# A four-stage transformer block on one core: POOL's products and sums, DVE's row work, filler matmuls and one zero-fill store moved to other places

## The chip, the cores and the metric

The kernel runs on one NeuronCore of a Trainium2 chip. The metric is the device time of one execution in microseconds (us). Each engine (PE matmul, DVE vector, ACT scalar, POOL GpSimd, SP for DMA issue) runs its own list of instructions in order, and they meet only at semaphores.

## The reference

Sixteen sequences of 64 rows of 256 numbers pass through four residual stages. In short:

```python
x = x + tanh(g_xattn[0]) * attention(layernorm(x), mask, ctx)      # 32 heads of 8, rope, plus a second softmax over ctx
x = x + tanh(g_ffn[0])  * top1_of_8(layernorm(x), wg, W, b)        # 8 experts of 256x256, computed for all rows, one kept
x = x + tanh(g_xattn[1]) * wkv(w, u, k=layernorm(x), v=ctx)        # a recurrence over the 64 rows, k and v as inputs
x = x + tanh(g_ffn[1])  * top2_of_8(layernorm(x), w1, w2, w3)      # silu(x w1) * (x w3), then w2, integer softmax weights

def wkv_step(p, q, o, kt, vt):                                     # per channel, along the rows
    no = max(o, u + kt);  A, E = exp(o - no), exp(u + kt - no)
    y = (A * p + E * vt) / (A * q + E)
    no2 = max(w + o, kt); A2, E2 = exp(w + o - no2), exp(kt - no2)
    return A2 * p + E2 * vt, A2 * q + E2, no2, y
```

## The kernel before

The 1024 rows are eight tiles of 128 rows (two sequences each). Tile t runs through the first three stages in a software pipeline: while tile t is in attention, tile t-1 is in the first expert stage and its wkv, and tile t-2 is finishing wkv and being stored. `over_tiles` writes this for each engine as `first` (tile 0), tile 1, a hardware loop over tiles 2 to 5, tile 6, and `last` (tile 7). After that comes the last expert stage, 23 slots of 128 gathered rows. No scheduler is at work: the order on each engine is the order in which the functions stand, and `after(engine, semaphore, tile, per, n)` is a wait for the n-th signal of a tile.

The names that matter:

- `row_scores(t, units)` on PE computes eight score blocks of tile t without exact masking, and `maxima(t, units)` on DVE takes their maxima, straight from the PSUM banks `bank_s`. They alternate, two banks deep. Blocks 0 to 3 of tile t+1 are computed at the end of tile t.
- `heads(u)` on DVE (L1107 to L1114) divides the attention output `Oc` and leaves `ao` (semaphore `ao_in`). PE's `turn_heads` transposes it, ACT copies it (`aoT`), PE's `output` multiplies it by wo, and DVE's `residual1` adds it. Layer norm 1 and the expert stage hang on that.
- wkv of tile u: `wkv_max`, `wkv_diff`, `wkv_clamps` on DVE, `decay` on ACT (three exponentials, `dec_exp` 1 to 3: `EX`, and the two halves of `VE`), `wkv_products` on POOL (L355, `VE` times ctx), `wkv_den` and `wkv_num` on DVE (scans, L1180 and L1186), `wkv_sums` on POOL (L363, L368), then the inverse and the output on DVE in the next tile.
- `ctx_of` (L505) and `mask_of` (L509) are POOL copies; `mask_low` (L1082) is DVE's second part of the mask, needed by the first `row_scores` block of a tile.
- `fill` (L1817) and `constant_products` (L1839) are matmuls on constants whose result nobody reads; each takes a place of 512 columns.
- SP issues, per tile, `high_rows` (L438, two copies of 512 KB from `Qx` to `Q2`) and `shift_rows` (L424, two small copies). All four raise `m_row`, and `low_and_shift` on PE (L1791) waits for them at the first score of the tile. In tile 0 SP also stores a block of zeros from `ys0`, which DVE sets in the midst of its tile 0 (`zr`).

Of the kernel before, what the change touches and what calls it, by code (L numbers as in the profile page):

```python
# [16 lines left out]
P = 128  # L17
# [49 lines left out]
def build(nc, A, out, H4):  # L67
# [16 lines left out]
    with ctx:  # L84
# [264 lines left out]
        def wkv_products(eng, u):  # L349

            v = CT[:, :, bass.ts(u, P)]
            for i in range(2):
                after(eng, dec_exp, u, 3, 2 + i)
                eng.sem_inc(held, 1)
                eng.tensor_tensor(VE[:, i, 0, :, :].rearrange("p (c b) s -> p c (b s)", c=KT),  # L355
                                  VE[:, i, 1, :, :].rearrange("p (c b) s -> p c (b s)", c=KT), v,
                                  ALU.mult).then_inc(ev_in, 1)
# [28 lines left out]
        def _(sp):  # L386
# [39 lines left out]

            def store(u, par):
                after(sp, x3_in, u, 1, 1)
                sp.dma_start(out_rows[:, u, :], X[:, u, :]).then_inc(x_out, 16)
                after(sp, ln_done[3], u, 1, 1)  # L430
                sp.dma_start(H4_rows[:, u, :], h4[par][:, :]).then_inc(h4_out, 16)
# [15 lines left out]
            def first():  # L447
                tile(0, 0)
                sp.wait_ge(zr, 1)
                sp.dma_start(out[B * S:B * S + P, :], ys[0][:, :]).then_inc(z_out, 16)  # L450

            over_tiles(sp, first, tile, lambda t, par: tile(t, par, True))


# [36 lines left out]
        def _(pool):  # L491
# [51 lines left out]
            def tile(t, par, prev2, nxt2):  # L543
                rstd_of(1, t - 1)
                mask_of(t + 1, 1 - par)
                if nxt2:
                    rstd_of(0, t + 2)
                low_h2(t - 1, True)
                if prev2:
                    rstd_of(3, t - 2)  # L550
                rstd_of(2, t - 1)
                if nxt2:
                    after(pool, ln_done[2], t - 1, 1, 1)
                    ctx_of(t + 2)
                wkv_products(pool, t - 1)
                after(pool, ao_in, t, 1, 1)
                wkv_sums(pool, t - 1)
# [79 lines left out]
        def _(act):  # L637
# [169 lines left out]
            def second_half(t, par, prev2, nxt2):  # L807
# [7 lines left out]
                evac_kT(t + 1, 1 - par, range(1, BT))  # L815
                if prev2:
                    router(t - 2)
                if not (isinstance(t, int) and t == 0):
                    evac_kk(t - 1)
# [175 lines left out]
        def _(dve):  # L995
# [180 lines left out]
            def wkv_den(u):  # L1176
                after(dve, dec_exp, u, 3, 2)
# [284 lines left out]
            def keys_and_norm(t, par, nxt2):  # L1462
                low_k(t + 1, 1 - par, 0)
                if nxt2:
                    ln_apply(0, t + 2)
                mask_low(t + 1, 1 - par)
                low_k(t + 1, 1 - par, 1)
                if not (isinstance(t, int) and t == 0):
                    wkv_max(t - 1)
                if not (isinstance(t, int) and t == 0):  # L1470
                    wkv_diff(t - 1)
                    wkv_clamps(t - 1)
                maxima(t + 1, range(3))
                if not (isinstance(t, int) and t == 0):
                    wkv_den(t - 1)
                    wkv_num(t - 1)

            def first():
# [15 lines left out]
                sum_k(1, 1)  # L1494
                dve.wait_ge(prep_act, 2)
# [3 lines left out]
            def tile(t, par, prev2, nxt2):  # L1499
                u, w = t - 1, t - 2  # L1500
                if nxt2:
                    row_stats(0, t + 2)
                heads(u)
                maxima(t, range(3, 6))
# [27 lines left out]
                if prev2:  # L1532
                    after(dve, h4_out, w - 1, 16, 32)
                    ln_apply(3, w, par)
                row_stats(2, u)
                sum_k(t + 1, 0)
# [142 lines left out]
        def _(pe):  # L1679
# [367 lines left out]
            def second_half(t, par, prev2, nxt2):  # L2047
                prev = not (isinstance(t, int) and t == 0)
                attend(t, par, 3, prev, True)
                if prev2:  # L2050
# [16 lines left out]
                row_scores(t + 1, 1 - par, range(2, 3))  # L2067
                if prev:
                    fill(t + 1, 2)
                values(t, par, 3, prev)  # L2070
# [24 lines left out]
            def tile(t, par, prev2, nxt2):  # L2095
                row_scores(t, par, range(4, 5))
                after(pe, o_in, t - 1, G, G)
                constant_products(bo, 2)
# [235 lines left out]
```

## Time and profile before

| what | value |
|---|---|
| median of 3 runs | 506.93 us (505.72 to 511.58) |
| the profiled execution | 511.58 us, of which 509.4 us are the span of the engines' work |
| mean TensorE clock granted | 0.976 of full speed |
| PE busy | 474.1 us, 93% of the span |
| DVE, ACT, POOL busy | 379.1, 259.2, 175.0 us |
| tiles 1 to 6 | 57.8 to 258 us, some 33.6 us each |

The profiled execution is the slowest of the three, 4.65 us above the median. Times in the rows further down count from the start of its span. A merged row stands for several instructions of one kind in a row, and a busy PE is not a PE at its peak, because matmuls overlap.

### The profile page before, as it was taken

Reading aid. Unit: us, or ns where it says so; the run is one execution under the profiler, and the core shown is the slowest. Engines: PE = TensorE matmul, PEld = TensorE weight load, DVE = VectorE, ACT = ScalarE, POOL = GpSimd, SP = SyncE. Lnnn points to the kernel's source line nnn. Section 1 sums busy time; section 2 is a strip of 40 time slices with the busy share of each in tenths; the row PEclk is TensorE's granted clock in tenths of the full one; section 3 lists DMA queues with packets and bytes.
Section 4 is the critical chain, followed back from the end, with each engine's and each line's share of the span. In section 5 each row is a group of like instructions: output and inputs, shape, how many; then the busy total and the mean of one; then the engine's idle time right before and its main releaser. Section 6 shows DMA issues by size and latency. Waiting matters only on the chain. (4 is left out here: it accounts for less than half of the span.)

```text
span 509.4 us, 10461 instructions
## 1 busy us (share of the span) xinstructions
PE 474.1 (93%) x3159; PEld 359.4 (71%) x3160; DVE 379.1 (74%) x1007; ACT 259.2 (51%) x562; POOL 175.0 (34%) x228
## 2 busy tenths in 40 slices
PE   4968999999999999999989999899899999999993
PEld 2737768678687686786877765556688788888882
DVE  5875678888998888989877889857685575675640
ACT  2663175284572753846712353425356666666641
POOL 4224112423215024231131151315254575565422
PEclk9997699999999999999999899999899999999998
DMA  7940401204004022040040589638557668678621
GB/s 233 281 82 2 82 6 36 55 23 84 15 12 84 25 42 46 21 82 17 13 87 23 227 312 378 197 90 292 190 149 252 184 229 255 184 230 225 186 22 21
DMA packets 24769, 63.37 MB, mean 124 GB/s; under 512 B 5176, under 2 KB 15296, under 8 KB 21792
## 3 DMA queue, kind: packets, MB, share of 16 engines
q1 hardware_dynamic: 19456, 56.38, 36.4%
q0 software_dynamic: 4416, 6.03, 6.7%
q10 hardware_dynamic: 864, 0.54, 0.3%
q8 instruction: 18, 0.29, 0.3%
q14 instruction: 15, 0.12, 0.1%
HBM read 48.79 MB, written 5.24 MB: 106 GB/s over the span
## 5 line engine op out<-in xcount | busy, mean ns | idle before, releaser
L2019 PE MATMUL bank_o<-w,hT 128*128 (+1 forms) x276 | 70.0, 396 | 2.1 <-DVE hT L1392 1.0
L1406 DVE TENSOR_TENSOR wl<-lw,wh 128x1024 fp32r<-128x1024 f32 (+1 forms) x54 | 60.9, 1129 | 1.4 <-ACT wh L639 1.4
L2019 PEld LDWEIGHTS bank_o<-w,hT 128*128 128x128 f32 (+1 forms) x276 | 49.9, 193 | 16.9 <-issue 11.9
L1091 DVE TENSOR_REDUCE mx<-bank_s 128x8 f32<-128x512 f32 x64 | 42.8, 687 | 16.3 <-PE bank_s L1754 16.0
L639 ACT ACTIVATE wh<-lw 128x1024 fp32r<-128x1024 f32 (+1 forms) x54 | 52.8, 980 | 1.9 <-DMA lw<-in_w 1.9
L498 POOL TENSOR_SCALAR rstd<-mv 128x1 f32<-128x1 f32 x32 | 9.2, 288 | 120.4 <-DVE mv L1011 120.3
L1752 PE MATMUL bank_s<-Kh,Qx 128*128 128x128 f32 x256 | 42.3, 289 | 2.4 <-DVE mk L1082 1.8
L1752 PEld LDWEIGHTS bank_s<-Kh,Qx 128*128 128x128 f32 x256 | 38.1, 200 | 6.8 <-DVE mk L1082 2.2
L593 POOL DMA_INDIRECT out_x<-ys,idx_out x18 | 29.0, 1609 | 36.4 <-ACT ys L911 35.6
L1809 PEld LDWEIGHTS bank_o<-Vx,Pt 128*64 128x64 f32 x1024 | 34.1, 143 | 10.0 <-issue 5.8
L680 ACT ACTIVATE Qx<-qs,CN 128x512 fp32r<-128x512 f32 x56 | 35.8, 713 | 7.1 <-DVE qs L1064 7.0
L1399 DVE TENSOR_TENSOR hh<-sg,bank_s 128x256 f32<-128x256 f32 x46 | 19.0, 418 | 27.2 <-ACT sg L900 25.3
L703 ACT ACTIVATE Pt<-bank_t 128x512 f32<-128x512 f32 x48 | 28.6, 596 | 20.0 <-PE bank_t L1791 19.6
L1809 PE MATMUL bank_o<-Vx,Pt 128*64 128x18 f32 x1024 | 37.2, 216 | 1.5 <-ACT Pt L703 1.0
L1146 DVE SCALAR_TENSOR_TENSOR X<-bank_t,comb,X 128x256 f32<-128x256 f32 (+1 forms) x64 | 30.7, 480 | 3.1 <-PE bank_t L1869 1.0
L911 ACT ACTIVATE ys<-bank_o,tb 128x256 f32<-128x256 f32 x23 | 10.9, 473 | 39.8 <-PE bank_o L2019 37.7
L1392 DVE COPY hT<-bank_c 128x256 f32<-128x256 f32 x23 | 9.8, 425 | 27.1 <-PE bank_c L2008 27.1
L581 POOL DMA_INDIRECT xg<-normed,idx_in x17 | 24.4, 1433 | 14.2 <-POOL idx_in L578 14.2
L578 POOL COPY idx_in<-gi 128x1 int32 (+1 forms) x17 | 26.9, 1584 | 0.0
L900 ACT ACTIVATE sg<-bank_s 128x256 f32<-128x256 f32 x46 | 17.6, 384 | 18.2 <-PE bank_s L1983 13.1
L1999 PE MATMUL bank_s<-wh,xh 128*128 128x512 f32 x72 | 24.2, 417 | 0.0
L1999 PE MATMUL bank_s<-wl,xh 128*128 128x512 f32 x72 | 22.7, 397 | 0.0
(352 smaller groups left out, 1158.1 us busy)
## 6 DMA issues: line engine op xcount, KB each, us to landing
lw<-in_w SPq DMA_DIRECT2D x18, 1408.0 KB
Q<-Qx SPq DMA_DIRECT2D x16, 512.0 KB
up<-in_w SPq DMA_DIRECT2D x5, 1408.0 KB, 7.6
w<-in_w SPq DMA_DIRECT2D x4, 1536.0 KB, 12.8
Pt<-in_WT SPq DMA_DIRECT2D x1, 1024.0 KB, 10.5
CT<-in_ctxT SPq DMA_DIRECT2D x1, 896.0 KB, 9.3
X<-in_x SPq DMA_DIRECT2D x1, 768.0 KB, 7.4
out_x<-X SPq DMA_DIRECT2D x6, 128.0 KB, 1.7
```

Source lines behind the costliest of these rows:

```text
L578: pool.tensor_copy(idx_in[par][:, :], gi[:, bass.ts(j - N1, 1)]).then_inc(idx_cp, 1)
L593: pool.indirect_dma_start(rows, bass.IndirectOffsetOnAxis(ap=at_rows, axis=0), ys[par][:, :], None, compute_op=ALU.add).then_inc(added, 16)
L639: return act.activation(dst, src, ACT.Copy, scale=scale)
L680: act.activation(Qx[par][:, :, :, h, :], qs[:, :, :, :].bitcast(F32), ACT.Copy, scale=CN[:, C_HM + h:C_HM + h + 1]).then_inc(qx, 1)
L703: act.activation(Pt[:, g % 2, :, b, :], ((bc, ba)[b] if g == 0 else bt[b])[:, :].rearrange("p (h q) -> p h q", h=HG), ACT.Exp).then_inc(p_ ...
L1091: dve.tensor_reduce(mx[:, :, b, g, :].rearrange("p s n -> p n s"), bs[n % 2][:, :].rearrange("p (n s k) -> p n s k", n=NP, s=2), AX.X, ALU ...
L1146: link(dve.scalar_tensor_tensor(X[:, u, :], bt[n % 2][:, j * HID:(j + 1) * HID], comb[:, e:e + 1], X[:, u, :], ALU.mult, ALU.add))
L1406: dve.tensor_tensor(wl[par][:, :, at:at + k], lw[par][:, :, at:at + k], wh[par][:, :, at:at + k].bitcast(F32), ALU.subtract).then_inc(w_lo, 1)
L1752: pe.matmul(o[:, p * P:(p + 1) * P], Qx[par][:, g, b, 2 * p:2 * p + 2, :], Kh[par][:, b, g, :], start=(p == 0), stop=False)
L1809: ins = pe.matmul(bo[b * S:(b + 1) * S, h * VW:(h + 1) * VW], Pt[:, g % 2, h, b, :], Vx[par][:, g * HG + h, b, :, :].rearrange("p s d -> p ...
L1999: ins = pe.matmul(o, x[:, c, :], w[:, c, cols], start=(i == 0 and c == 0), stop=(i == 2 and c == KT - 1))
L2019: ins = pe.matmul(bo[:, 0:HID], hT[0:k, i, :], w2[0:k, bass.ts(e, 1), i, :].rearrange("p o n -> p (o n)"), start=(i == 0), stop=(i == IT - 1))
```

## The change

No arithmetic is added or removed. On each engine, instructions and waits are put elsewhere:

- SP: the store of zeros stands ahead of tile 0's `high_rows`, with its wait for `zr`.
- POOL: both products wait for the third exponential and then follow each other; they stand ahead of `ctx_of`, which no longer waits for `ln_done[2]`; `wkv_sums` no longer waits for `ao_in` of the same tile, that is for the end of `heads`.
- DVE: `wkv_den` waits for the third exponential and stands ahead of the third of the three maxima; `mask_low` moves up to layer norm 2; `ln_apply(0)` goes behind `wkv_max`; `row_stats(0)` goes from ahead of `heads` to behind the next maximum.
- PE: the two `constant_products` ahead of `turn_heads` are gone, two `fill` products stand behind score block 3, and two others change places with a `row_scores` block.
- ACT: the router's logits are copied ahead of the second `evac_kT`.

```diff
         def wkv_products(eng, u):
+            after(eng, dec_exp, u, 3, 3)
             v = CT[:, :, bass.ts(u, P)]
             for i in range(2):
-                after(eng, dec_exp, u, 3, 2 + i)
-                eng.sem_inc(held, 1)
                 eng.tensor_tensor(VE[:, i, 0, :, :].rearrange("p (c b) s -> p c (b s)", c=KT),
...
+            sp.wait_ge(zr, 1)
+            sp.dma_start(out[B * S:B * S + P, :], ys[0][:, :]).then_inc(z_out, 16)
...
-            def first():
-                tile(0, 0)
-                sp.wait_ge(zr, 1)
-                sp.dma_start(out[B * S:B * S + P, :], ys[0][:, :]).then_inc(z_out, 16)
-            over_tiles(sp, first, tile, lambda t, par: tile(t, par, True))
+            over_tiles(sp, lambda: tile(0, 0), tile, lambda t, par: tile(t, par, True))
...
                 rstd_of(2, t - 1)
+                wkv_products(pool, t - 1)
                 if nxt2:
-                    after(pool, ln_done[2], t - 1, 1, 1)
                     ctx_of(t + 2)
-                wkv_products(pool, t - 1)
-                after(pool, ao_in, t, 1, 1)
                 wkv_sums(pool, t - 1)
...
                 exps(t, 4)
-                evac_kT(t + 1, 1 - par, range(1, BT))
                 if prev2:
                     router(t - 2)
+                evac_kT(t + 1, 1 - par, range(1, BT))
...
             def wkv_den(u):
-                after(dve, dec_exp, u, 3, 2)
+                after(dve, dec_exp, u, 3, 3)
...
             def keys_and_norm(t, par, nxt2):
                 low_k(t + 1, 1 - par, 0)
-                if nxt2:
-                    ln_apply(0, t + 2)
-                mask_low(t + 1, 1 - par)
                 low_k(t + 1, 1 - par, 1)
                 if not (isinstance(t, int) and t == 0):
                     wkv_max(t - 1)
+                if nxt2:
+                    ln_apply(0, t + 2)
...
-                maxima(t + 1, range(3))
+                maxima(t + 1, range(2))
                 if not (isinstance(t, int) and t == 0):
                     wkv_den(t - 1)
+                maxima(t + 1, range(2, 3))
+                if not (isinstance(t, int) and t == 0):
                     wkv_num(t - 1)
...
                 sum_k(1, 1)
+                mask_low(1, 1)
                 dve.wait_ge(prep_act, 2)
...
                 u, w = t - 1, t - 2
+                heads(u)
+                maxima(t, range(3, 4))
                 if nxt2:
                     row_stats(0, t + 2)
-                heads(u)
-                maxima(t, range(3, 6))
+                maxima(t, range(4, 6))
...
+                sum_k(t + 1, 0)
                 row_stats(2, u)
-                sum_k(t + 1, 0)
+                mask_low(t + 1, 1 - par)
                 row_norm(2, u)
...
                 attend(t, par, 3, prev, True)
+                if prev:
+                    fill(t + 1, 2)
                 if prev2:
                     turn_h4(t - 2, par)
...
                 attend(t, par, 7, prev, True)
-                row_scores(t + 1, 1 - par, range(2, 3))
                 if prev:
                     fill(t + 1, 2)
+                row_scores(t + 1, 1 - par, range(2, 3))
...
             def tile(t, par, prev2, nxt2):
                 row_scores(t, par, range(4, 5))
-                after(pe, o_in, t - 1, G, G)
-                constant_products(bo, 2)
                 turn_heads(t - 1, True)
```

Three places in the lists of instructions. First SP's, from its last weight load to the end of tile 0. Before:

```order
L413 DMA wg<-in_wgateT 128x2x8
L438 DMA Q<-Qx 64x4x512 [waits qx,filled]
L438 DMA Q<-Qx 64x4x512
L424 DMA Q<-mhl 2x32x128 [waits m_hi]
L424 DMA Q<-mhl 2x32x128 [waits m_lo]
L450 DMA out_x<-ys 128x256 [waits zr]
```

And now:

```order
L412 DMA wg<-in_wgateT 128x2x8
L427 DMA out_x<-ys 128x256 [waits zr,filled]
L440 DMA Q<-Qx 64x4x512 [waits qx]
L440 DMA Q<-Qx 64x4x512
L423 DMA Q<-mhl 2x32x128 [waits m_hi]
L423 DMA Q<-mhl 2x32x128 [waits m_lo]
```

The store of zeros and its wait for DVE stand ahead of all four copies into Q2 instead of behind them.

Second POOL's list at the end of tile 1 (each later tile has the same order), from the last layer norm to the sums. Before:

```order
L500 TENSOR_TENSOR rstd<-rstd,mhalf 128x1 [waits ln2_eps]
L505 COPY HC<-CT 128x2x64 [waits kv_mm,ln2_done]
L505 COPY HC<-CT 128x2x64
L355 TENSOR_TENSOR VE<-VE,CT 128x256 [waits dec_exp] x2
L363 TENSOR_TENSOR ND<-PQ,EX 128x256 [waits wkv_step,ao_in]
L363 TENSOR_TENSOR ND<-PQ,EX 128x256
L368 TENSOR_TENSOR ND<-ND,VE 128x256 [waits nd_mul,ev_in]
L368 TENSOR_TENSOR ND<-ND,VE 128x256 [waits nd_mul]
```

And now:

```order
L497 TENSOR_TENSOR rstd<-rstd,mhalf 128x1 [waits ln2_eps]
L354 TENSOR_TENSOR VE<-VE,CT 128x256 [waits dec_exp]
L354 TENSOR_TENSOR VE<-VE,CT 128x256
L502 COPY HC<-CT 128x2x64 [waits kv_mm]
L502 COPY HC<-CT 128x2x64
L362 TENSOR_TENSOR ND<-PQ,EX 128x256 [waits wkv_step]
L362 TENSOR_TENSOR ND<-PQ,EX 128x256
L367 TENSOR_TENSOR ND<-ND,VE 128x256 [waits nd_mul,ev_in]
L367 TENSOR_TENSOR ND<-ND,VE 128x256 [waits nd_mul]
```

The sums now wait for the scans alone (`wkv_step`), and the copies stand between products and sums.

Third DVE's list from the first maximum of the next tile to `ao`, across the loop's branch. Before:

```order
L1091 TENSOR_REDUCE mx<-bank_s 128x4x2 [waits s_mm] x2
L1180 SCALAR_TENSOR_TENSOR PQ<-EX,VE 128x64 [waits dec_exp]
L1180 SCALAR_TENSOR_TENSOR PQ<-EX,VE 128x64 x3
L1186 SCALAR_TENSOR_TENSOR PQ<-EX,VE 128x64 [waits ev_in]
L1186 SCALAR_TENSOR_TENSOR PQ<-EX,VE 128x64 x3
L343 UNCONDITIONAL_BRANCH
L1006 ISA
L1006 BN_STATS st<-X 128x6
L337 ISA
L1107 RECIPROCAL rec<-Oc 128x64 [waits o_in]
```

And now:

```order
L1086 TENSOR_REDUCE mx<-bank_s 128x4x2 [waits s_mm]
L1175 SCALAR_TENSOR_TENSOR PQ<-EX,VE 128x64 [waits dec_exp]
L1175 SCALAR_TENSOR_TENSOR PQ<-EX,VE 128x64 x3
L1086 TENSOR_REDUCE mx<-bank_s 128x4x2 [waits s_mm]
L1181 SCALAR_TENSOR_TENSOR PQ<-EX,VE 128x64 [waits ev_in]
L1181 SCALAR_TENSOR_TENSOR PQ<-EX,VE 128x64 x3
L343 UNCONDITIONAL_BRANCH
L343 ISA
L1102 RECIPROCAL rec<-Oc 128x64 [waits o_in]
```

The first set of scans (the denominators) stands ahead of the third maximum, and the row statistics are gone from between the second set and `heads`.

## Rows read from the trace of the kernel before

**Rows 1.** The page's line of PE and its granted clock in 40 slices.

```profile
PE 474.1 (93%) x3159; PEld 359.4 (71%) x3160; DVE 379.1 (74%) x1007; ACT 259.2 (51%) x562; POOL 175.0 (34%) x228
PEclk9997699999999999999999899999899999999998
```

**Rows 2.** PE in order of time, tile 3 and the start of tile 4: start, us, instruction.

```profile
124.47 0.63 PE L1839 MATMUL bank_o<-w0h,Idup 128*128 128x512 f32 x2
...
130.10 0.44 PE L1685 MATMUL bank_t<-CN,h 128*128 128x128 f32 x2 [0.33 <-DVE h L1023]
...
158.08 0.63 PE L1839 MATMUL bank_o<-w0h,Idup 128*128 128x512 f32 x2
158.55 0.38 PE L1685 MATMUL bank_c<-CN,ao 128*128 128x128 f32 x2
```

**Rows 3.** DVE in order of time, end of tile 3 to `ao`.

```profile
154.10 0.87 DVE L1180 TENSOR_TENSOR_SCAN PQ<-EX,VE 128x64 f32<-128x64 f32 x4
154.89 0.81 DVE L1186 TENSOR_TENSOR_SCAN PQ<-EX,VE 128x64 f32<-128x64 f32 x4
155.62 0.40 DVE L1006 BATCH_NORM_STATS2 st<-X 128x6 f32 x1
155.94 0.53 DVE L1107 RECIPROCAL rec<-Oc 128x64 f32<-128x64 f32 x1
...
156.73 0.76 DVE L1110 TENSOR_TENSOR On<-Oc,rec 128x256 f32<-128x256 f32 x2
157.53 0.42 DVE L1114 TENSOR_TENSOR ao<-On 128x256 f32<-128x256 f32 x1
```

**Rows 4.** POOL, and ACT's last two exponentials, in the same stretch.

```profile
152.19 0.71 ACT L762 ACTIVATE VE<-AR 128x256 f32<-128x256 f32 x2
...
152.85 1.42 POOL L355 TENSOR_TENSOR VE<-VE,CT 128x256 f32<-128x256 f32 x2 [5.93 <-ACT VE L762]
158.03 1.32 POOL L363 TENSOR_TENSOR ND<-PQ,EX 128x256 f32<-128x256 f32 x2 [3.75 <-DVE ao L1114]
159.32 1.41 POOL L368 TENSOR_TENSOR ND<-ND,VE 128x256 f32<-128x256 f32 x2
```

**Rows 5.** POOL beside DVE at 296.6 us, in order of time.

```profile
296.62 1.42 POOL L355 TENSOR_TENSOR VE<-VE,CT 128x256 f32<-128x256 f32 x2 [0.51 <-ACT VE L762]
296.65 0.76 DVE L1287 TENSOR_TENSOR used<-used,stay 128x48 bf16<-128x48 bf16 x1
```

**Rows 6.** POOL L500: durations in ns (shortest, median, longest) of all 32.

```profile
L500 POOL TENSOR_TENSOR rstd<-rstd,mhalf x32: 567/568/987, 5.2 to 329.0; 128x1 f32<-128x1 f32 x32
```

**Rows 7.** SP in order of time: start and length of the issue.

```profile
21.49 1.56 SPq L438 DMA_DIRECT2D Q<-Qx  x2
29.81 1.22 SPq L424 DMA_DIRECT2D Q<-mhl  x2
32.70 0.37 SPq L450 DMA_DIRECT2D out_x<-ys  x1
50.75 1.32 SPq L438 DMA_DIRECT2D Q<-Qx  x2
```

**Rows 8.** Stretches of 1 us: busy times, granted clock, DMA share, GB/s.

```profile
52.00:53.00 1.00, 1.00 (x24) 1.00 (x22) 1.00 (x7) 0.00 (x0) 0.00 (x0) 0.50 0.99 186
...
57.00:58.00 1.00, 1.00 (x6) 1.00 (x6) 0.00 (x0) 0.38 (x1) 0.00 (x0) 0.50 0.86 156
```

**Rows 9.** Tile 0 in order of time, on PE, ACT, POOL and DVE.

```profile
34.54 0.47 PE L1791 MATMUL bank_c<-Q,Kl 128*128 128x512 f32 x1
...
44.20 0.66 PE L1752 MATMUL bank_s<-Kh,Qx 128*128 128x128 f32 x4 [1.80 <-DVE mk L1082]
...
36.50 0.60 ACT L703 ACTIVATE Pt<-bank_c 128x512 f32<-128x512 f32 x1
...
41.59 2.40 POOL L517 TENSOR_TENSOR w0l<-VE,w0h 128x1024 fp32r<-128x1024 f32 x1
...
41.81 2.33 DVE L1082 TENSOR_TENSOR mk<-MK,mk 64x128 fp32r<-64x128 f32 x1
```

## The prediction

> **What bounds the kernel now.** I read the page first: PE is busy 93% of the span, and its clock is full nearly everywhere, with a dip in the fourth and fifth slices [rows 1]. Then PE in order of time. From one start of L1839 to the next, 124.47 to 158.08, a tile takes 33.6 us, and the only idle time that stands there is a few tenths, such as 0.33 us at 130.10 behind layer norm 1 [rows 2]. So the tiles are bound by PE, and a change to DVE or POOL counts only if it makes PE wait. One place is tight: `turn_heads` at 158.55 needs `ao`, which DVE finishes at 157.53 + 0.42 = 157.95 [rows 2, 3]. Between them stand the two constant products, from 158.08, so the true slack of `ao` against the real work of PE is 158.08 - 157.95, a tenth of a us. What comes next is bound to `heads` as well, since the maximum behind it frees the bank of the next score block. Last, the first tile: there PE waits 1.80 us for the mask at 44.20, and around it other engines and the copies into Q2 decide [rows 9].
>
> **PE's own edits.** Two constant products leave ahead of `turn_heads`: 158.55 - 158.08 = 0.47 us less per tile [rows 2]. Two of the same shape come in behind score block 3, where no wait stands in the trace that could swallow them: 0.47 us more. The pair that changes places with a `row_scores` block costs nothing; the block comes half a us later, and its maximum is now placed later too. Sum over a tile: 0, if `ao` is ready at 158.08. If it is not, the products that covered the wait are gone, and the 0.47 us in the second half are paid all the same.
>
> **Products and denominators.** The second half of VE is done at 152.19 + 0.71 = 152.90; the layer norm that now stands ahead of the clamps makes that perhaps 0.1 later (my choice; ACT's other work hides most of it). Before, POOL's products ran from 152.85 to 154.27, and the scans came at 154.10, when the products were over [rows 3, 4]. Now both wait for the same signal, 153.0, and both read two tiles of SBUF. What happens then is shown at 296.62: a DVE instruction on 48 elements that starts 0.03 us after the first of two POOL multiplications lasts 0.76 us, that is until that multiplication is over [rows 5]. The first tile shows it larger: the mask subtraction takes 2.33 us beside a POOL instruction of 2.40 us, and ends 0.15 us after it [rows 9]. It also goes the other way: POOL's L500 takes 987 ns at most against a median of 568 [rows 6]. So I let the two engines take turns at such instructions. Eight scans (0.87 + 0.81 us) and two products (1.42) are then one queue of 3.1 us from 153.0: 156.1 at best. With the third maximum between the two sets of scans, and POOL's two copies in the way of the second, 156.9 at worst. Before it was 155.70. So the numerators end 0.4 to 1.2 us later; I take 0.75. The statistics that stood next, 155.62 to 155.94, give 0.3 back.
>
> **Sums against heads.** `wkv_sums` waited for `ao`: it began at 158.03, 0.08 us after it, while DVE went on with maxima, which read PSUM [rows 3, 4]. Without that wait POOL starts when the scans end, together with the reciprocal of `heads`. `heads` has four instructions with two inputs in SBUF (L1108, two of L1110, L1114), POOL four instructions of 1.32 / 2 = 0.66 and 1.41 / 2 = 0.70 us. If POOL runs through and DVE slips in between, DVE's last multiplication starts only behind POOL's third boundary or so, and `heads` lasts 1.25 us longer than its 2.01. If they take turns strictly, each DVE instruction pays a POOL one: 0.2 + 0.6 + 0.7 + 0.7 = 2.2 us longer. Below zero is not possible here, since nothing in `heads` gets shorter. I take 1.7, the middle, because rows 5 show POOL undelayed by a tiny DVE instruction and rows 6 show it delayed by a larger one.
> The Trainium skill (SBUF — State Buffer, Who interferes with whom) calls the shared port pair an exclusive lock held for the whole instruction, also between a DVE instruction with two SBUF inputs and a GpSimd one that reads SBUF. By that rule alone it would be the upper end, 2.2 us; rows 5 agree with its first half.
>
> **A tile in sum.** `ao` comes 0.75 - 0.3 + 1.7 = 2.15 us later, with 0.15 us of that free. The stretch behind it starts about 2.1 later, and the second half adds 0.47: 2.5 us per tile (bounds 0.4 - 0.3 + 1.25 - 0.15 + 0.47 = 1.7, and 1.2 - 0.3 + 2.2 + 0.47 = 3.6). This happens once in each of tiles 1 to 6: 6 x 2.5 = 15 us (10 to 21.5).
>
> **The store of zeros.** DVE sets the zeros just ahead of 32.70 [rows 7]. Before, the two big copies of tile 0 were issued at 21.49, long in advance. Now SP stands still until 32.70, and they are issued from 33.1. How long they take is seen in tile 1: issued at 50.75, moving 176 GB/s or so from 52 to 58 [rows 7, 8]; 7.3 us from first issue to the end, 1.05 MB. So they land at 33.1 + 7.3 = 40.4, with the store's 128 KB ahead of them and the small rows behind them 40.8. PE's L1791 needed them at 34.54; ACT's first exponential, which started at 36.50, now starts at some 41.3: 4.8 us later [rows 9]. Against that, the wait of 1.80 us for the mask at 44.20 goes, since `mask_low(1, 1)` is done ahead of it. Left are 3.0 us; bounds 2 and 6, because the clock fell near there anyway and can fall earlier now that PE is idle for 6 us. The half speed (0.50 of full, the lower of its two levels of 1.2 and 2.4 GHz) is seen at 52 to 58 [rows 8], and I take as much of it after as before. I set 3.5.
>
> **Edits at nothing.** The wait for `ln_done[2]`, the router's copy ahead of `evac_kT` (some 0.1 us on ACT, which is busy 51%), `row_stats(0)` behind a maximum (its value is used after layer norm 1), and four NOP-like increments on POOL and DVE: ahead of all of them stands PE's work of a tile. If that cover goes, each costs its own tenths.
>
> **Sum.** 511.58 + 15 + 3.5 = 530.1 us for an execution like the profiled one. The profiled one stood 4.65 us above the median of 506.93, so the forecast is 525.5 us.
>
> **Rivals.**
> *The two engines do not hinder each other enough to matter* (POOL's sums fall between DVE's instructions, or PE hides the rest). For it: L363 and L368 keep 0.66 to 0.70 us wherever they stand. Against it: rows 5 and 9. Then tiles cost 0 to 0.5 us each, and the first tile its 3.5: 510 us, up to 513.
> *The clock falls in the tiles.* PE would be idle for some 2 us in each tile, and in the first tile a wait of 1.80 us was followed by a stretch at 0.50 that lasted beyond 58 [rows 8, 9]. At half speed, 13 us of it cost 6.5. One to four such falls give 532 to 552; I take 538. The Trainium skill (TensorE: Matmul & The Clock Gate, HAM oscillation — how this bites in real kernels) says just this of matmul loops with gaps in them. Against it: in tile 0 the gap was not alone, and in slices 6 to 20 the clock stays at 9 tenths or more [rows 1]; one gap of 2 us in 36 us of full work is less than that.
> *Faster.* `ao` is in time: DVE's statistics moved away from ahead of `heads`, so with no collisions `ao` is ready before 158.08, the 0.47 us are gained ahead of `turn_heads`, and the two fills behind block 3 take the place of waits I did not see; 6 x 0.47 = 2.8. If also the stretch at half speed of slices four and five does not come, which cost 6.5 us, the time is 506.9 + 3.5 - 2.8 - 6.5 = 501 us. It decides from the point where `heads` is delayed by less than 0.5 us.
> *The change does not do what it says*: it does, on every engine the order is the new one; only the removed wait for `ao_in` could be idle, if the scans ended after `heads`, which DVE's order excludes.
>
> **How the numbers follow.** Forecast (tiles 1.7 to 3.6 each, 517 to 534): 0.55. Little collision (508 to 517): 0.17. Falls of the clock (534 to 552): 0.14. Faster or nothing (498 to 508): 0.14. The range 509 to 537 leaves out some 0.2. A measurement of this kernel tells about 1%, 5 us, from no change: faster than 501.9: 0.08; within 501.9 to 512.0: 0.15; slower: 0.77.
>
> **What would show it.** In the trace after: SP's L440 at 33 us and L1791 near 41; L1105 and L1109 longer than 0.76 and 0.42, POOL's L362 right behind the scans; PE idle about 2 us ahead of `turn_heads`, waiting for `ao`; tiles of 36 us. If the tiles are 33.6 us long, my collisions are wrong. If L1791 starts before 37, the copies are faster than in tile 1. If the clock line shows dips in slices 6 to 20, it was the third case.

## The result and the profile after

The changed kernel takes **525.68 us** (median of 4 executions, 523.75 to 527.79), the kernel before 507.06 us on the same chip (505.72 to 511.58). The ratio is 1.036, 95% interval 1.029 to 1.043: slower, and 0.2 us from the forecast of 525.5 us. The profiled execution of the changed kernel took 526.25 us with a span of 524.1 us. In the changed kernel's listing the line numbers are up to 5 lower, but for SP's copies (L440, was L438): `turn_heads` is L1684, `heads` L1102 to L1109, the products `wkv_products` L354 and the sums `wkv_sums` L362 and L367, the product of the queries' shift and the low keys L1790.

The page's line of PE and its granted clock, to be read beside [rows 1]:

```profile
PE 475.7 (91%) x3159; PEld 359.9 (69%) x3160; DVE 391.4 (75%) x1007; ACT 260.1 (50%) x562; POOL 174.9 (33%) x228
PEclk9985999999899998999998999999999999999998
```

PE has the same number of instructions and 1.6 us more busy time, but a span 14.7 us longer. DVE is busy 12.3 us longer with the same 1007 instructions: something lengthens them. The clock's dip at the start has moved to slices three and four, and there are new eights in slices 11, 16 and 22.

PE in order of time, at the end of a tile, which answers to [rows 2]:

```profile
130.88 0.33 PE L1753 MATMUL bank_s<-mk,Idup 128*128 128x256 f32 x1
132.64 0.44 PE L1684 MATMUL bank_c<-CN,ao 128*128 128x128 f32 x2 [1.42 <-DVE ao L1109]
133.24 0.67 PE L1751 MATMUL bank_s<-Kh,Qx 128*128 128x128 f32 x4 [0.16 <-DVE mx L1086]
...
134.58 1.21 PE L1751 MATMUL bank_s<-Kh,Qx 128*128 128x128 f32 x4
```

PE now waits 1.42 us for `ao`, where the two constant products stood before. The same four matmuls on `Kh` take 0.67 us at 133.24 and 1.21 us at 134.58. The stretches of 2 us around them say why: the column behind the busy times is the granted clock.

```profile
132.00:134.00 2.00, 1.20 (x8) 0.96 (x9) 2.00 (x4) 0.38 (x1) 0.30 (x1) 1.00 0.55 102
134.00:136.00 2.00, 2.00 (x11) 1.83 (x10) 1.54 (x5) 0.00 (x0) 0.00 (x0) 0.67 0.00 0
136.00:138.00 2.00, 2.00 (x8) 1.48 (x8) 1.84 (x5) 0.00 (x0) 1.13 (x4) 0.50 0.00 0
```

The clock fell to the lower of its two levels (0.50 of full) behind the idle time, and came back at 138. The same happened at 206 to 210 and at 278 to 281.5 us, not behind the equal waits in the other tiles.

DVE in the same tile, which answers to [rows 3]; after them the row of the kernel before that [rows 3] leave out:

```profile
125.89 1.95 DVE L1175 TENSOR_TENSOR_SCAN PQ<-EX,VE 128x64 f32<-128x64 f32 x4
127.76 0.66 DVE L1086 TENSOR_REDUCE mx<-bank_s 128x8 f32<-128x512 f32 x1
128.34 0.82 DVE L1181 TENSOR_TENSOR_SCAN PQ<-EX,VE 128x64 f32<-128x64 f32 x4
129.08 0.53 DVE L1102 RECIPROCAL rec<-Oc 128x64 f32<-128x64 f32 x1
129.64 0.34 DVE L1103 TENSOR_TENSOR rec<-rec,thg 128x32 f32<-128x32 f32 x1
130.01 1.71 DVE L1105 TENSOR_TENSOR On<-Oc,rec 128x256 f32<-128x256 f32 x2
131.76 0.83 DVE L1109 TENSOR_TENSOR ao<-On 128x256 f32<-128x256 f32 x1
```

```profile
156.50 0.19 DVE L1108 TENSOR_TENSOR rec<-rec,thg 128x32 f32<-128x32 f32 x1
```

And ACT's last two exponentials and POOL in the same stretch, which answer to [rows 4]:

```profile
125.14 0.71 ACT L757 ACTIVATE VE<-AR 128x256 f32<-128x256 f32 x2
...
126.04 1.42 POOL L354 TENSOR_TENSOR VE<-VE,CT 128x256 f32<-128x256 f32 x2 [7.70 <-ACT VE L757]
...
129.24 1.33 POOL L362 TENSOR_TENSOR ND<-PQ,EX 128x256 f32<-128x256 f32 x2 [1.32 <-DVE PQ L1181]
130.53 1.77 POOL L367 TENSOR_TENSOR ND<-ND,VE 128x256 f32<-128x256 f32 x2
```

Put the two lists side by side. The first scans, beside L354, last 1.95 us where they lasted 0.87. L1105, beside L362 and L367, lasts 1.71 instead of 0.76, L1109 0.83 instead of 0.42. The reciprocal, which has one input, and the maximum, which reads PSUM, keep their lengths (0.53, 0.66). POOL pays as well: its sums take 1.33 + 1.77 = 3.10 us instead of 2.73. `heads` ends 3.51 us after it begins (129.08 to 132.59), 1.5 us more than before. The numerators end 3.3 us behind ACT's last exponential (125.85 to 129.16), before 2.8 (152.90 to 155.70).

The start of the kernel, SP first (answers to [rows 7]), then PE:

```profile
32.05 0.37 SPq L427 DMA_DIRECT2D out_x<-ys  x1
32.45 1.30 SPq L440 DMA_DIRECT2D Q<-Qx  x2
33.80 4.60 SPq L423 DMA_DIRECT2D Q<-mhl  x2
```

```profile
43.78 0.76 PE L1790 MATMUL bank_c<-Q,Kl 128*128 128x512 f32 x1 [9.82 <-issue]
44.34 0.63 PE L1790 MATMUL bank_a<-Q,Kl 128*128 128x512 f32 x1
```

The first of these products started at 34.54 before [rows 9]. "issue" is what the profile says where it has no releaser; PE waits here for the rows of `Q2`. The length of 0.63 us for 512 columns (0.40 at full clock) shows that PE's work begins at half speed. The clock had fallen at 35.7 us, in the idle time, and it stays down until 52.8 us.

**Where the time stands.** The starts of `turn_heads`, tile by tile, split the span. Before: 58.68 in tile 1, 258.76 in tile 7. After: 62.69 and 276.90. So the start costs 4.0 us, and six tiles cost 214.21 - 200.08 = 14.1 us, together 18.1. But the profiled executions differ by 14.7 us only; some 3.4 us come back later. Most of them do so at one place, PE at the gathered rows of one chunk of the routed experts. First the kernel before, then the changed one:

```profile
360.83 0.44 PE L1958 MATMUL bank_t<-CN,xg 128*128 128x128 f32 x2 [1.84 <-DMA xg<-normed,idx_in]
```

```profile
377.02 0.44 PE L1957 MATMUL bank_t<-CN,xg 128*128 128x128 f32 x2 [0.66 <-DMA xg<-normed,idx_in]
```

The kernel before waited 1.84 us for a gather, the changed one 0.66 us, and behind the longer wait the clock fell, as its stretches show; in the changed kernel it stayed at 1.00.

```profile
360.00:364.00 4.00, 2.75 (x9) 2.17 (x10) 2.57 (x8) 1.12 (x2) 0.00 (x0) 0.81 0.14 38
364.00:368.00 4.00, 4.00 (x17) 2.66 (x17) 0.88 (x5) 1.47 (x3) 0.28 (x1) 0.76 0.87 287
```

That is 1.2 us of wait and (0.19 + 0.24) x 4 = 1.7 us of clock. None of the change's instructions stands there; it is a difference of that one execution. From `turn_heads` of tile 7 to the end of the span the kernel before took 250.6 us in it, the changed kernel 247.2 us, and the profiles of eleven of the twelve experiments 246.0 to 248.2 us. So nearly all of the 4.65 us by which it stood above the median lie there.

### The profile page after: what moved, and what is told of

Its sections match the earlier page's. It is cut to its first block and busy times, and to the rows that moved or that the text cites. A ratio compares the mean times of both kernels' runs of the same rounds, so it can differ in the third digit from the quotient of the medians.

```text
span 524.1 us, 10435 instructions
## 1 busy us (share of the span) xinstructions
PE 475.7 (91%) x3159; PEld 359.9 (69%) x3160; DVE 391.4 (75%) x1007; ACT 260.1 (50%) x562; POOL 174.9 (33%) x228
## 5 line engine op out<-in xcount | busy, mean ns | idle before, releaser
L2018 PE MATMUL bank_o<-w,hT 128*128 (+1 forms) x276 | 68.3, 389 | 2.4 <-issue 1.4
L2018 PEld LDWEIGHTS bank_o<-w,hT 128*128 128x128 f32 (+1 forms) x276 | 48.8, 189 | 16.7 <-issue 12.0
L495 POOL TENSOR_SCALAR rstd<-mv 128x1 f32<-128x1 f32 x32 | 7.7, 239 | 145.4 <-DVE mv L1006 145.4
L354 POOL TENSOR_TENSOR VE<-VE,CT 128x256 f32<-128x256 f32 x14 | 10.1, 741 | 47.2 <-ACT VE L757 47.2
## 6 DMA issues: line engine op xcount, KB each, us to landing
Pt<-in_WT SPq DMA_DIRECT2D x1, 1024.0 KB, 11.1
```

What stands on the lines that cost most here:

```text
L2018: ins = pe.matmul(bo[:, 0:HID], hT[0:k, i, :], w2[0:k, bass.ts(e, 1), i, :].rearrange("p o n -> p (o n)"), start=(i == 0), stop=(i == IT - 1))
```

## The experiments

Each run gave one profile and a median beside the kernel before, whose own medians lay between 506.4 and 507.1 us; the ratios are to these. Line numbers shift by a few from run to run. Two numbers from each profile carry the reading: the start of `turn_heads` in tile 1 ("start"), and the time from there to `turn_heads` of tile 7 ("six tiles").

| kernel | median us | ratio to before, 95% | start | six tiles |
|---|---|---|---|---|
| before | 507.06 | | 58.68 | 200.08 |
| changed | 525.68 | 1.036 (1.029-1.043) | 62.69 | 214.21 |
| changed, sums wait | 515.38 | 1.019 (1.011-1.027) | 60.71 | 203.08 |
| changed, zeros behind | 514.71 | 1.018 (1.010-1.026) | 50.61 | 215.56 |
| before, sums alone | 515.96 | 1.018 (1.010-1.026) | 58.63 | 207.56 |
| before, early mask | 499.94 | 0.988 (0.981-0.995) | 50.35 | 200.26 |
| before, zeros alone | 510.73 | 1.010 (1.007-1.013) | 60.25 | 200.26 |
| before, products alone | 508.11 | 1.007 (1.002-1.012) | 56.83 | 201.45 |
| changed, PE kept busy | 523.47 | 1.033 (1.029-1.038) | 61.34 | 211.83 |
| DVE's and ACT's moves alone | 500.01 | 0.989 (0.983-0.994) | 50.23 | 200.04 |
| before, PE's part alone | 511.27 | 1.010 (1.006-1.014) | 58.16 | 204.13 |
| early mask, zeros between | 505.26 | 0.997 (0.993-1.000) | 56.83 | 200.35 |
| the moves, no products ahead | 497.67 | 0.982 (0.976-0.988) | 52.42 | 197.97 |
| the same, two fills less | 496.13 | 0.981 (0.975-0.987) | 50.09 | 197.25 |

**The sums wait again.** The changed kernel with

```
                 ctx_of(t + 2)
+            after(pool, ao_in, t, 1, 1)
             wkv_sums(pool, t - 1)
```

> The changed kernel with one line put back: POOL's sums of a tile wait again until heads has written ao. Theory A (the two engines hinder each other): the two multiplications L1105 last 0.76 us together again and L1109 0.42 us, heads is 2.0 us instead of 3.5, and PE's idle time ahead of turn_heads falls from 1.42 us to about 0.1 (what is left comes from the later numerators). Tiles go from 35.7 to about 34.3 us, and the two falls of the clock in tiles 2 and 4, 1.7 us each, go with the idle time: 525.7 - 6 x 1.35 - 3.4 = 514 us. Theory B (PE's cover and the two added fills carry the cost, POOL does not matter): heads may get shorter, but the time stays at 522 us or above.

Measured: 515.38 us, 10.3 less than the changed kernel, six tiles in 203.08. DVE and POOL of this run, in order of time:

```profile
126.42 0.76 DVE L1106 TENSOR_TENSOR On<-Oc,rec 128x256 f32<-128x256 f32 x2
127.21 0.42 DVE L1110 TENSOR_TENSOR ao<-On 128x256 f32<-128x256 f32 x1
...
127.71 1.32 POOL L362 TENSOR_TENSOR ND<-PQ,EX 128x256 f32<-128x256 f32 x2 [3.25 <-DVE ao L1110]
```

With POOL behind `ao` both instructions of `heads` have their old lengths to the hundredth, and no fall of the clock is left in the tiles. Theory A holds; in this company the sums cost 214.21 - 203.08 = 11.1 us of the tiles, the two falls of the clock included. But 3.0 us remain.

**The sums alone.** The kernel before without that same line, `after(pool, ao_in, t, 1, 1)`.

> The kernel before with one line taken out: POOL's sums don't wait for ao. Theory A: they begin with heads at 155.6 us of its trace, heads lasts 3.5 us instead of 2.0, and PE waits some 1.4 us ahead of the constant products, which stood 0.13 us behind ao: 507 + 6 x 1.35 = 515 us, and up to 518.5 us if the clock falls in every second tile as in the changed kernel. Theory B (the change of order around heads and the lost cover carry the cost): 507 to 509 us.

Measured: 515.96 us; six tiles cost 7.5 us more. DVE, then POOL:

```profile
123.75 0.53 DVE L1106 RECIPROCAL rec<-Oc 128x64 f32<-128x64 f32 x1
124.31 0.65 DVE L1107 TENSOR_TENSOR rec<-rec,thg 128x32 f32<-128x32 f32 x1
124.99 1.76 DVE L1109 TENSOR_TENSOR On<-Oc,rec 128x256 f32<-128x256 f32 x2
126.79 0.43 DVE L1113 TENSOR_TENSOR ao<-On 128x256 f32<-128x256 f32 x1
```

```profile
123.58 1.32 POOL L363 TENSOR_TENSOR ND<-PQ,EX 128x256 f32<-128x256 f32 x2 [1.50 <-DVE PQ L1185]
124.87 1.60 POOL L368 TENSOR_TENSOR ND<-ND,VE 128x256 f32<-128x256 f32 x2
```

One wait less on POOL, which changes nothing in the lists of PE and DVE, makes `heads` 1.46 us longer (123.75 to 127.22, against 2.01) and the kernel 1.8% slower. Even an instruction on 32 columns lasts 0.65 us instead of 0.19, since it runs beside one of POOL's. This agrees with the exclusive lock of the shared port pair in the Trainium skill (SBUF — State Buffer, Who interferes with whom), and with its exception: the reciprocal, with one input in SBUF, keeps its 0.53 us. The size is less than strict turns would give, which I had set as the upper end with 2.2 us.

**Products and denominators alone.** The kernel before with

```
 def wkv_products(eng, u):
+    after(eng, dec_exp, u, 3, 3)
     for i in range(2):
-        after(eng, dec_exp, u, 3, 2 + i)
-        eng.sem_inc(held, 1)
...
 def wkv_den(u):
-    after(dve, dec_exp, u, 3, 2)
+    after(dve, dec_exp, u, 3, 3)
...
-    maxima(t + 1, range(3))
+    maxima(t + 1, range(2))
     wkv_den(t - 1)
+    maxima(t + 1, range(2, 3))
     wkv_num(t - 1)
```

and `ctx_of` behind the products on POOL.

> The kernel before with POOL's products and DVE's denominators as in the changed kernel (both wait for the third signal of ACT, the denominators stand ahead of the third maximum), sums still behind ao. Theory A (hindrance): the four scans of the denominators last 1.95 us instead of 0.87 where they meet L354, ao comes 0.6 to 0.75 us later, and since it was 0.13 us early, PE idles some 0.5 us ahead of the constant products: 507 + 6 x 0.5 = 510 us. Theory B (PE's slack takes it): 507 us. If the clock falls with waits of half a us, up to 514 us.

Measured: 508.11 us, six tiles 1.4 us longer, which is 0.23 us each. DVE:

```profile
117.89 1.75 DVE L1179 TENSOR_TENSOR_SCAN PQ<-EX,VE 128x64 f32<-128x64 f32 x3
119.56 0.66 DVE L1090 TENSOR_REDUCE mx<-bank_s 128x8 f32<-128x512 f32 x1
120.14 0.82 DVE L1185 TENSOR_TENSOR_SCAN PQ<-EX,VE 128x64 f32<-128x64 f32 x4
```

The collision is there (three scans in 1.75 us), but little of it reaches PE. One part goes into time in which DVE used to wait: before, the third maximum stood ahead of the scans and waited 0.57 us for its score block (the row stands with PE's part below); now the scans fill that time. For the rest, the two constant products ahead of `turn_heads` still stand in this kernel: `ao` is ready at 123.21, and `turn_heads` starts behind the products at 123.27, without a wait. Both theories had a part of it.

**PE's part alone.** The kernel before with

```
                 attend(t, par, 3, prev, True)
+                if prev:
+                    fill(t + 1, 2)
...
                 row_scores(t, par, range(4, 5))
-                after(pe, o_in, t - 1, G, G)
-                constant_products(bo, 2)
                 turn_heads(t - 1, True)
```

and the exchange of the other two fills with a score block.

> The kernel before with PE's part of the change alone: the wait for o_in and the two constant products leave the place ahead of turn_heads, two fills come in behind attention block 3, one pair of fills and a row_scores block change places. Theory A: the moved products are neither gained nor lost, since 0.47 us go and 0.47 us come: 507 us, with turn_heads 33.4 us apart as before. Theory B: DVE and ACT, which make ao, are held back by the fills as PE is, so that ao is 0.3 to 0.4 us late where the cover is gone: 507 + 6 x 0.35 = 509 us.

Measured: 511.27 us, six tiles 4.05 us longer, 0.68 us each. Theory B, at nearly twice its 0.35 us. PE:

```profile
125.22 0.33 PE L1754 MATMUL bank_s<-mk,Idup 128*128 128x256 f32 x1
125.70 0.44 PE L1685 MATMUL bank_c<-CN,ao 128*128 128x128 f32 x2 [0.16 <-DVE ao L1114]
126.31 0.66 PE L1752 MATMUL bank_s<-Kh,Qx 128*128 128x128 f32 x4 [0.17 <-DVE mx L1091]
```

PE waits 0.16 us for `ao` and 0.17 us for the maximum behind it, where the two products used to cover such waits. Why `ao` misses PE is seen at DVE's third maximum, with which its way to `ao` begins. The kernel before:

```profile
119.88 0.69 DVE L1091 TENSOR_REDUCE mx<-bank_s 128x8 f32<-128x512 f32 x1 [0.57 <-PE bank_s L1754]
```

And this one:

```profile
121.23 0.69 DVE L1091 TENSOR_REDUCE mx<-bank_s 128x8 f32<-128x512 f32 x1 [1.03 <-PE bank_s L1754]
```

In both, `ao` is ready about 4.4 us after this row starts (124.38 and 125.64). But the score block that the maximum reads now stands behind a pair of fills instead of ahead of it. The maximum waits for it, and PE's way from that block to `turn_heads` is some 0.4 us shorter. So the exchange, which looks free on PE, makes `ao` late, and the two fills behind block 3 lengthen the tile besides. No run has the one without the other, so how the 0.68 us divide between them is not shown.

**PE kept busy.** The changed kernel with

```
                 row_scores(t, par, range(4, 5))
+                after(pe, o_in, t - 1, G, G)
+                constant_products(bo, 6)
                 turn_heads(t - 1, True)
```

> The changed kernel with six constant products (six times 0.235 us = 1.41 us) ahead of turn_heads, where PE idled 1.42 us. They need no more time than the idle time that they fill. If that idle time is what lets the clock fall in tiles 2 and 4 (and once at 278 us), the clock stays full in all tiles, tiles keep 35.7 us, and the time is 525.7 - 3.4 = 522.3 us or 1 us less. Rival (the falls have another cause): they stay, and the time is 525.7 us or somewhat above.

Measured: 523.47 us, six tiles 2.4 us shorter, though PE does more. PE:

```profile
129.47 1.55 PE L1838 MATMUL bank_o<-w0h,Idup 128*128 128x512 f32 x6
131.09 0.44 PE L1684 MATMUL bank_c<-CN,ao 128*128 128x128 f32 x2
```

The products end when `ao` comes, and between tile 1 and tile 7 no stretch of 2 us has a granted clock under 0.97. The two tiles in which it fell took 36.67 and 36.61 us in the changed kernel; here none takes over 35.71. So the falls come from the idle time, and each costs 1.0 us of the tile, less than the 1.7 us by which PE was slow, since PE then waits less for DVE: the wait of 0.43 us for layer norm 1, which stands at 102.47 in a tile without a fall, is missing in both.

**The store of zeros behind the copies.** The changed kernel with the store and its wait put back behind `tile(0, 0)`.

> The changed kernel with the store of zeros put back behind tile 0's copies on SP. If the store alone makes the 4.0 us by which turn_heads of tile 1 comes later (58.68 to 62.69), the copies of tile 0 are issued at 21.5 us again, L1790 starts at 34.5 us instead of 43.8, and the time is 525.7 - 4 = 521.7 us; since mask_low of tile 1 now stands ahead of it, the wait of 1.80 us at 44.2 is gone as well, which gives 520 us, and 514 us if the stretch at half speed (about 13 us of it, 6.5 us lost) was due to that wait. Rival: that stretch comes anyway and other engines hold tile 1, then 525 us.

Measured: 514.71 us, 11.0 less. `turn_heads` of tile 1 stands at 50.61, 12.1 us earlier than in the changed kernel and 8.1 earlier than before. The third of the times that I had named, 514 us: the wait for the mask is gone, and no half speed is left ahead of 122 us.

**The early mask alone.** The kernel before with

```
                 sum_k(1, 1)
+                mask_low(1, 1)
                 dve.wait_ge(prep_act, 2)
```

and no `mask_low` of tile 1 in `keys_and_norm(0, ...)`.

> The kernel before with one piece of the change: the subtraction for the mask of tile 1 stands right behind the keys of tile 1 in the first tile, and not behind low_k of batch 0. PE's wait of 1.80 us at 44.20 then goes: 507 - 1.8 = 505 us. If that wait was what brought the stretch at half speed from 45 to 58.7 us (some 6.5 us lost), the time is 498.7 us. Rival: the subtraction runs beside POOL's 2.40 us instruction wherever it stands and something else of DVE is late in its place: 507 us.

Measured: 499.94 us, 1.2% faster than the kernel before. The clock line, and DVE's subtraction beside POOL's multiplication:

```profile
PEclk9999999999999999999999999999999999999998
...
38.69 0.29 DVE L1082 TENSOR_TENSOR mk<-MK,mk 64x128 fp32r<-64x128 f32 x1
...
38.81 2.41 POOL L517 TENSOR_TENSOR w0l<-AR,w0h 128x1024 fp32r<-128x1024 f32 x1 [9.73 <-DVE kr L1059]
```

The subtraction starts 0.12 us ahead of POOL's instruction and lasts 0.29 us; before, it started 0.22 us behind one and lasted 2.33 [rows 9]. `turn_heads` of tile 1 comes 8.3 us earlier: 1.80 us of wait, and 6.5 us for the 13.7 us at half speed behind it, nearly half of them.

**The store of zeros alone.** The kernel before with `sp.wait_ge(zr, 1)` and the store moved ahead of `tile(0, 0)`.

> The kernel before with one piece of the change: the store of zeros and its wait stand ahead of tile 0's copies on SP. Between the changed kernel and the one with the store put back, turn_heads of tile 1 moved by 12.1 us (62.69 to 50.61), between the kernel before and the one with the early mask by 8.3 us (58.68 to 50.35). Theory A (the late copies replace the wait for the mask and the stretch at half speed behind it, they don't add to them): turn_heads of tile 1 at about 62.7 us, 4 us later than before, and 507 + 4 = 511 us. Theory B (the two add up): turn_heads at 71 us, 519 us.

Measured: 510.73 us, 4.1 more than the runs of the kernel before beside it: theory A. SP, then PE:

```profile
33.95 4.53 SPq L424 DMA_DIRECT2D Q<-mhl  x2
```

```profile
43.55 0.77 PE L1789 MATMUL bank_c<-Q,Kl 128*128 128x512 f32 x1 [9.45 <-issue]
```

The copies come as late as in the changed kernel, but without the wait for the mask behind them. In this execution the clock was back at 46.9 us, and `turn_heads` stood at 60.25; in the changed kernel it was back at 52.8, and 62.69. The two runs with the changed kernel's whole start, sums waiting and PE kept busy, had it back at 47.8 and 47.0, and stood at 60.71 and 61.34. So 1 to 2 us of the start vary with the clock.

**Zeros between.** The kernel with the early mask, and in `tile`

```
                 high_rows(t, par)
+                if isinstance(t, int) and t == 0:
+                    sp.wait_ge(zr, 1)
+                    sp.dma_start(out[B * S:B * S + P, :], ys[0][:, :])...
                 shift_rows(t)
```

> The kernel before with the early mask, and the store of zeros with its wait between the two big copies of tile 0 and its two issues of small rows. Theory A (what the store costs is the megabyte of copies queued behind its wait): the copies go out at 21.3 us, only the small rows go out late, at 32.7 instead of 29.4 us, in 1.2 us and not in 4.6; the first low-part product of PE moves from 34.1 to 35.5 us at most, and the time is 500 + 1.4 = 501 us. Theory B (the store or its wait itself holds the small rows): the issue lasts 4.6 us again, that product starts at 39 us or later, and the time is 505 us or more.

Measured: 505.26 us (502.62 to 512.05). The profiled execution took 510.33 us. From `turn_heads` of tile 7 to its end it lasted 250.9 us, against 246.1 with the early mask alone, so only its start is read here. SP, then PE:

```profile
32.31 0.37 SPq L445 DMA_DIRECT2D out_x<-ys  x1
32.73 1.22 SPq L424 DMA_DIRECT2D Q<-mhl  x2
```

```profile
37.44 0.77 PE L1791 MATMUL bank_c<-Q,Kl 128*128 128x512 f32 x1 [3.16 <-issue]
```

The issue takes 1.22 us and not 4.6, so it is the megabyte ahead of it that holds the small issues back; that half of theory A holds. But the rows are there only at 37.4, 3.5 us after their issue ended, not at 35.5. PE idles 3.16 us, the clock falls and is back at 46.8 us. A delay of 3 us in 64 KB costs some 5 us here (505.26 against 499.94), which is theory B's time, reached in another way.

**DVE's and ACT's moves alone.** The changed kernel with the sums, the products and denominators, PE's order and the store as before.

> The changed kernel with four of its parts taken back (the store of zeros, POOL's sums, products with denominators, PE's order with the two fills). Left are DVE's moves (early masks, layer norm statistics behind a maximum, low_k in a row) and ACT's router. Theory A: none of these costs, and the early mask of tile 1 gives what it gave alone: 500 us. Since ao comes 0.3 us earlier, while PE has its two constant products ahead of it, nothing more is gained. Rival: the layer norm behind wkv_max delays ACT's exponentials and so the numerators, and tiles are 0.1 to 0.3 us longer: 501 to 502 us.

Measured: 500.01 us and 200.04 for six tiles. These moves cost nothing, and together they give what the mask of tile 1 gave alone.

**No products ahead of `turn_heads`.** The kernel with DVE's and ACT's moves alone, and

```
                 row_scores(t, par, range(4, 5))
-                after(pe, o_in, t - 1, G, G)
-                constant_products(bo, 2)
                 turn_heads(t - 1, True)
```

> The kernel with DVE's and ACT's moves only (500.0 us), without the wait for o_in and the two constant products ahead of turn_heads, and with nothing in their place. Theory A: there ao comes 0.3 us earlier than in the kernel before, so it is ready some 0.4 us ahead of the place where the products stood; their 0.47 us go nearly whole: 500 - 6 x 0.4 = 497.6 us. Theory B: the score block behind turn_heads waits for the maxima, which stand behind heads on DVE, and what PE gains it waits there: 500 us. Rival: with less work on PE the clock falls in one of two tiles, 1.0 us each: 500 to 503 us.

Measured: 497.67 us, six tiles in 197.97, which is 2.07 us less (0.35 each). PE, then DVE:

```profile
117.98 0.39 PE L1687 MATMUL bank_c<-CN,ao 128*128 128x128 f32 x2
```

```profile
117.11 0.43 DVE L1114 TENSOR_TENSOR ao<-On 128x256 f32<-128x256 f32 x1
```

`ao` is ready at 117.54, in time. So the change holds two edits that give something here: `row_stats(0)` out of the way of `heads`, and no products ahead of `turn_heads`, with nothing put in elsewhere. No run takes the products out without the other moves.

**Two fills less.** The same without the `fill(t + 1, 2)` behind score block 2.

> The kernel of the last experiment (497.7 us) without the two fills behind score block 2 as well; the four fills behind the layer norm's transpose stay. There ao was ready at 117.54 us, 0.43 us ahead of turn_heads at 117.98, and the third maximum stands ahead of the place of the fills, so DVE is not late by their absence. Theory A: 0.43 of the 0.47 us go in each tile, 497.7 - 6 x 0.43 = 495.1 us, and PE begins to wait for ao by some 0.05 us. Theory B: the fills keep the clock up or cover a wait for ACT's exponential that the trace does not show, and the time is 497.7 us or more.

Measured: 496.13 us, the fastest kernel here, 1.9% below the kernel before (1.3 to 2.5%). Six tiles got 0.7 us shorter, not 2.6. PE:

```profile
111.08 1.11 PE L1811 MATMUL bank_o<-Vx,Pt 128*64 128x18 f32 x32 [0.20 <-ACT Pt L703]
```

The fills had covered a wait for ACT's exponential, which now shows as 0.20 us in four tiles: theory B, for some of it. The rest of the 1.5 us lies in the start (50.09 against 52.42, where the run before had a fall of the clock at 32 to 40 us).

## Why the prediction was right, and which of its steps were not

**What bounds the kernel.** PE, and the slack of `ao` of a tenth of a us: right. Taking two products away ahead of it and 1.5 us of hindrance in `heads` came through to PE nearly whole.

**Sums against heads.** Forecast 1.7 us longer, measured 1.5 (1.46 alone). The mechanism was right. The size was the middle between two ends and not worked out; that it came within 0.2 us is partly luck.

**Products and denominators.** Forecast 0.75 us later numerators, measured 0.5 (3.3 us behind ACT instead of 2.8), near the lower end of 0.4. Alone, with the two constant products still ahead of `turn_heads`, they cost only 0.23 us per tile.

**PE's own edits.** I had "Sum over a tile: 0, if `ao` is ready at 158.08". Alone these edits cost 0.68 us per tile, 4.05 in all, without any collision with POOL, because the pair that changes places with a `row_scores` block makes the third maximum late, and `ao` with it. But in that run the maximum stands where it stood before. I had written "its maximum is now placed later too", and in the changed kernel it is: it stands behind the denominators, and its row at 127.76 shows no wait. So this run does not refute the step for the whole change, and its 0.68 us can't be carried over. With the sums waiting, everything else in the tiles costs 3.0 us together, 0.5 per tile, not 1.4 + 4.05; that is near the 0.47 that I added in the sum for a late `ao`, and leaves next to nothing for the numerators.

**A tile in sum.** Forecast 2.5 us, measured 14.13 / 6 = 2.36, but these are not the same sum. With the numerators 0.5 later, 0.3 back from the statistics and `heads` 1.5 longer, `ao` comes 1.7 us later and not 2.15. With PE kept busy, and so without falls of the clock, six tiles cost 11.75 us, 1.96 each; the other 2.4 us are nearly all the two falls. I had kept falls of the clock in a rival. That rival was right in mechanism and wrong in size: the clock fell twice between tiles 1 and 7, and not for 13 us of half speed but for 3.3 each time. By my own sign, a dip in slices 6 to 20, it was part of what came. Alone the three parts measured 7.5 + 1.4 + 4.05 = 12.9 us, with two falls 15.0; that 14.1 came together shows that they don't simply add up.

**The store of zeros.** Forecast 3.5 us, measured 4.0 at `turn_heads` of tile 1, but both parts were mis-sized. L1790 was to start at 41 and started at 43.78. The big transfers were right (SP's copies issued at 32.45, the DMA engines busy with them until about 39.6), but I put the small rows 0.4 us behind them. Their issue alone lasted 4.60 us, to 38.40, and PE started on them 5.4 us later; where the copies were long done, PE started 3.5 us behind the issue. And the wait for the mask was worth not 1.8 us but 8.3, with the half speed behind it. I wrote "I take as much of it after as before"; the traces show 13.7 us of it before and 9.0 of PE's work at it after. The two errors cancelled, and that is luck: late copies cost 12.1 us, the early mask gives 8.3.

**Edits at nothing.** Right: DVE's and ACT's moves without the rest left six tiles at 200.04 us, against 200.08.

**The sum.** For an execution like the profiled one I forecast 530.1 us; the profiled one of the changed kernel took 526.25. The 3.9 us between them are mostly the gather's wait and the clock behind it, 3 us, which that execution of the kernel before had and this one had not. Taking 4.65 us off for the median turned out right, though then I could not say which 4.65. That the forecast came within 0.2 us is luck in part: tiles without falls cost 11.75 us and not 15, the falls, which the sum did not hold, gave most of the difference back, and the start cost half a us more than I had set.

**What stays open.** Why the clock falls behind a wait of 1.42 us in one tile and not in the next, and why, with the sums waiting, it fell at 34.1 us, before the idle time of 9.33 us had begun. Four executions of the kernel before took only 501.0 to 502.4 us, with a mean granted clock of 0.991 to 0.994, close to the kernel with the early mask; none of them has a profile, so whether the clock stayed up behind the mask's wait is not shown. Of the start, 9.2 us of delay less 1.8 and 2.3 (the half speed that is less) leaves 5.1, not 4.0; the last 1.1 us I have not placed.

## What to carry to other kernels

Before you let an engine start earlier, look at which instructions then run beside it: a wait of POOL that looks like mere slack can be what keeps its two-input instructions off DVE's critical ones. A filler on PE is free only where another engine's chain runs beside it and is the later of the two; put ahead of what starts that chain it is paid. Here one pair of 0.47 us moved there and one put in place of a score block cost 0.68 us per tile. And price a short wait of PE together with the clock behind it: here 1.8 us of wait were worth over 6 us of the whole time.

## What the hardware did that I had not expected

- Two issues of 32 KB took 4.60 us on SP behind 1 MB of copies issued just before, and 1.22 us where those were done.
- PE idle for 1.80 us (with shorter gaps ahead of it) was followed by 13.7 us at half speed, idle for 9.8 us by 9.0 us of work at it in one run and, idle for 9.3 to 9.6 us, by 3.2 to 3.6 in three others, idle for 1.42 us by 3.3 us in every second tile or by none.
- A scan of 64 columns with two inputs in SBUF takes turns with POOL as a multiplication does: four of them lasted 1.95 us beside POOL's products instead of 0.87 us.
